# DLRM tower with a two-layer CIN: first loads packed and split over two queues, first VectorE and ScalarE work reordered

## What was changed

Identity and iota become one array (CONST), and the two halves of W0 and COMB become one array (w0). The small tables, w0 and the extra tables are issued by ScalarE instead of SyncE; SyncE keeps the ids, CONST, SELF and the extra ids, and then sends tile 1's small ids, the MLP weights and, after `part_l` has counted the first split of tile 0, W1 (layer 2's weights, 2496 KB). VectorE's memsets of X1 and XB move to its beginning, tile 0's extra one-hots move ahead of the tables' last split, and TensorE takes the first one-hot product ahead of the W0 mix. ScalarE splits the small tables ahead of making SEL. prepare_mlp moves from half-step 12 of tile 0 to before the first splits of tile 0, on both engines. The computation is unchanged. The diff, with the renamed arguments, an unchanged transpose's operand and parts of the host's packing cut:

```diff
@@ -72,7 +72,6 @@
 CONVERT_AT = 22
 LEAD_CONVERT_AT, LEAD_BUILD_AT = 14, (6, 6, 7, 8, 8, 9, 10, 10)
 H_AT = (5, 8, 12, 15)
-PREPARE_AT = 12
 
 MLP_FROM = 4
 MLP_INPUT_AT = (18, 20, 22, 24)
@@ -104,7 +103,7 @@
         engine.wait_ge(semaphore, value)
 
 
-def dlrm(nc, ids, sids, xids, tables, tsm, tsx, iota, sel, ident, w0a, w0b, comb, w1t, wt1, b1, wt2, b2, wt3, denset, y):
+def dlrm(nc, ids, sids, xids, tables, tsm, tsx, const, sel, w0, w1t, wt1, b1, wt2, b2, wt3, denset, y):
     ctx = ExitStack()
     with ctx:
@@ -114,7 +113,8 @@
             return ctx.enter_context(nc.semaphore(name))
 
         idx = sb("idx", [P, NT, NBIG], I32)
-        IOTA = sb("IOTA", [P, KT])
+        CONST = sb("CONST", [P, P + KT])
+        IDF, IOTA = CONST[:, 0:P], CONST[:, P:P + KT]
         X = sb("X", [P, 2, NBIG * D])
         X3 = sb("X3", [P, D, 3, F], BF16)
...
@@ -248,7 +247,7 @@
         m_filled, m_drained = sem("mlp_filled"), sem("mlp_drained")
         s_y = sem("y_stored")
 
-        NCONST, NWEIGHT = 3, 7
+        NCONST, NWEIGHT = 2, 7
         SPREAD = 16 * NB
 
         def step_pair(g):
@@ -319,24 +318,10 @@
         def _(sp):
             sp.dma_start(idx[:, :, :], ids.rearrange("p (t f) -> p t f", f=NBIG)).then_inc(idx_ready, 16)
             sp.dma_start(idxb[:, :], sids[0:1, :].partition_broadcast(P)).then_inc(idxb_ready, 16)
+            sp.dma_start(CONST[:, :], const).then_inc(s_in, 16)
             sp.dma_start(SELF, sel.rearrange("p (t m) -> p t m", m=P)).then_inc(s_in, 16)
-            sp.dma_start(IDF[:, :], ident).then_inc(s_in, 16)
-            sp.dma_start(IOTA[:, :], iota).then_inc(s_in, 16)
-            sp.dma_start(TS, tsm.rearrange("p (j s d) -> p j s d", j=KT, s=NS)).then_inc(s_ts, 16)
-            sp.dma_start(TSX, tsx.rearrange("p (j s d) -> p j s d", j=KT, s=NX)).then_inc(s_tx, 16)
             sp.dma_start(idxb_extra[:, :, :], xids.rearrange("o (t n) -> o t n", t=LEAD).partition_broadcast(P)
                          ).then_inc(idxbx_ready, 16)
-            for o, w in enumerate((w0a, w0b)):
-                sp.dma_start(W0S[:, o, :, :], w.rearrange("p (t h) -> p t h", h=HID)).then_inc(s_w0, 16)
-            sp.dma_start(COMB, comb.rearrange("p (t m) -> p t m", m=P)).then_inc(s_w0, 16)
-            sp.dma_start(WT2S[:, :, :], wt2.rearrange("(t p) m -> p t m", p=P)).then_inc(s_w, 16)
-            sp.wait_ge(s_zero, 1)
-            for r in (HH, LH, HL):
-                sp.dma_start(WTDS[r:r + DENSE, :], wt1[2 * P:2 * P + DENSE, :]).then_inc(s_w, 16)
-            sp.dma_start(WT3[:, :], wt3).then_inc(s_w, 16)
-            sp.dma_start(B1[:, :], b1).then_inc(s_w, 16)
-            sp.dma_start(B2[:, :], b2).then_inc(s_w, 16)
-            sp.dma_start(W1[:, :, :], w1t.rearrange("q (f h) -> q f h", h=HID)).then_inc(s_w1, 16)
 
             def small_ids(t):
@@ -363,8 +348,17 @@
                 sp.wait_ge(m_drained, place(c, UNITS - 1) + 1)
                 sp.dma_start(y[:, c * BC:(c + 1) * BC], YS).then_inc(s_y, 16)
 
+            small_ids(1)
+            sp.dma_start(WT2S[:, :, :], wt2.rearrange("(t p) m -> p t m", p=P)).then_inc(s_w, 16)
+            sp.wait_ge(s_zero, 1)
+            for r in (HH, LH, HL):
+                sp.dma_start(WTDS[r:r + DENSE, :], wt1[2 * P:2 * P + DENSE, :]).then_inc(s_w, 16)
+            sp.dma_start(WT3[:, :], wt3).then_inc(s_w, 16)
+            sp.dma_start(B1[:, :], b1).then_inc(s_w, 16)
+            sp.dma_start(B2[:, :], b2).then_inc(s_w, 16)
+            sp.wait_ge(part_l, 1)
+            sp.dma_start(W1[:, :, :], w1t.rearrange("q (f h) -> q f h", h=HID)).then_inc(s_w1, 16)
             sp.wait_ge(s_zero, 4)
-            small_ids(1)
             for n in range(NT):
                 if n == NT - 1:
                     sp.wait_ge(idxs_ready, NT)
@@ -522,31 +516,34 @@
                 A(WT2H[:, :, :], WT2S[:, :, :], ACT.Copy).then_inc(s_top, 1)
                 A(WTD[:, :], WTDS, ACT.Copy).then_inc(s_top, 1)
 
+            nc.scalar.dma_start(TS, tsm.rearrange("p (j s d) -> p j s d", j=KT, s=NS)).then_inc(s_ts, 16)
+            nc.scalar.dma_start(gflat[:, w0at:combat + (FULL + 1) * P], w0).then_inc(s_w0, 16)
+            nc.scalar.dma_start(TSX, tsx.rearrange("p (j s d) -> p j s d", j=KT, s=NX)).then_inc(s_tx, 16)
+            ts, tsx_flat = TS.rearrange("p j s d -> p (j s) d"), TSX.rearrange("p j s d -> p (j s) d")
+            tp = TP[0:VR, :, :, :, :].rearrange("p j s d x -> p (j s) d x")
+            tpx_flat = TPX[0:VR, :, :, :, :].rearrange("p j s d x -> p (j s) d x")
+            act.wait_ge(s_ts, 16)
+            A(tp[:, :, :, 0], ts, ACT.Copy).then_inc(ts_high, 1)
             act.wait_ge(s_in, 16 * NCONST)
-            A(SEL[:, :, :], SELF[:, 0:PT, :], ACT.Copy).then_inc(s_cst, 1)
+            A(IDB[:, :], IDF, ACT.Copy).then_inc(s_cst, 1)
             A(SELX[:, :], SELF[:, PT, 0:FX], ACT.Copy).then_inc(s_cst, 1)
-            A(IDB[:, :], IDF[:, :], ACT.Copy).then_inc(s_cst, 1)
-            act.wait_ge(s_ts, 16)
-            ts = TS.rearrange("p j s d -> p (j s) d")
-            tp = TP[0:VR, :, :, :, :].rearrange("p j s d x -> p (j s) d x")
-            A(tp[:, :, :, 0], ts, ACT.Copy).then_inc(ts_high, 1)
             act.wait_ge(ts_rest, 1)
             A(tp[:, :, :, 1], ts, ACT.Copy).then_inc(ts_mid, 1)
+            A(SEL[:, :, :], SELF[:, 0:PT, :], ACT.Copy).then_inc(s_cst, 1)
+            act.wait_ge(w0_summed, 1)
+            A(W0P[:, 1:PT, :], W0S[:, 0, 1:PT, :], ACT.Copy, scale=0.5).then_inc(w0_scaled, 1)
             act.wait_ge(s_tx, 16)
-            tsx_flat = TSX.rearrange("p j s d -> p (j s) d")
-            tpx_flat = TPX[0:VR, :, :, :, :].rearrange("p j s d x -> p (j s) d x")
             A(tpx_flat[:, :, :, 0], tsx_flat, ACT.Copy).then_inc(tx_high, 1)
+            copy_small(0, 0)
+            act.wait_ge(w0_mixed, 1)
+            A(W0P[:, 0, :], acc[0][:, 0:HID], ACT.Copy).then_inc(w0_scaled, 1)
             act.wait_ge(tx_rest, 1)
             A(tpx_flat[:, :, :, 1], tsx_flat, ACT.Copy).then_inc(tx_mid, 1)
-            act.wait_ge(w0_summed, 1)
-            A(W0P[:, 1:PT, :], W0S[:, 0, 1:PT, :], ACT.Copy, scale=0.5).then_inc(w0_scaled, 1)
-            act.wait_ge(w0_mixed, 1)
-            A(W0P[:, 0, :], acc[0][:, 0:HID], ACT.Copy).then_inc(w0_scaled, 1)
             act.wait_ge(w0_scaled, 2)
             A(W0H[:, 0:PT, :], W0P[:, :, :], ACT.Copy).then_inc(w0_high, 1)
-            copy_small(0, 0)
             copy_small(0, 1)
             copy_extra(0)
+            prepare_mlp()
             for k in range(len(FIRST_PARTS)):
                 first_part(0, k)
                 second_part(0, k)
@@ -569,8 +566,6 @@
                         first_part(n + 1)
                     if n + 1 < NT and h == split_at(n)[1]:
                         second_part(n + 1)
-                    if n == 0 and h == PREPARE_AT:
-                        prepare_mlp()
                     for c in range(CH):
                         if n < NT and h == 2 * H_AT[c] + 1:
...
@@ -708,42 +703,42 @@
                 TT(WTD[r, :], WTDS[r, :], WTD[r, :].bitcast(F32), ALU.subtract).then_inc(s_topl, 1)
 
             nc.vector.memset(WTDS, 0.0).then_inc(s_zero, 1)
+            nc.vector.memset(X1[:, :, 0, F:FX].bitcast(F32), 1.0).then_inc(s_zero, 1)
+            nc.vector.memset(X1[:, :, 1, F:FX].bitcast(F32), 0.0).then_inc(s_zero, 1)
+            nc.vector.memset(XB[:, :, :, :, :].bitcast(F32), 0.0).then_inc(s_zero, 1)
+            ts, tsx_flat = TS.rearrange("p j s d -> p (j s) d"), TSX.rearrange("p j s d -> p (j s) d")
+            tp = TP[0:VR, :, :, :, :].rearrange("p j s d x -> p (j s) d x")
+            tpx_flat = TPX[0:VR, :, :, :, :].rearrange("p j s d x -> p (j s) d x")
+            convert(0)
+            dve.wait_ge(ts_high, 1)
+            TT(ts, ts, tp[:, :, :, 0], ALU.subtract).then_inc(ts_rest, 1)
             dve.wait_ge(s_in, 16 * NCONST)
-            convert(0)
             for j in range(KT):
                 build(0, 0, j)
-            dve.wait_ge(ts_high, 1)
-            ts = TS.rearrange("p j s d -> p (j s) d")
-            tp = TP[0:VR, :, :, :, :].rearrange("p j s d x -> p (j s) d x")
-            TT(ts, ts, tp[:, :, :, 0], ALU.subtract).then_inc(ts_rest, 1)
-            dve.wait_ge(s_w0, 48)
+            dve.wait_ge(s_w0, 16)
             TT(W0S[:, 0, :, :], W0S[:, 0, :, :], W0S[:, 1, :, :], ALU.add).then_inc(w0_summed, 1)
             dve.wait_ge(ts_mid, 1)
             TT(tp[:, :, :, 2], ts, tp[:, :, :, 1], ALU.subtract).then_inc(ts_ready, 1)
             dve.wait_ge(tx_high, 1)
-            tsx_flat = TSX.rearrange("p j s d -> p (j s) d")
-            tpx_flat = TPX[0:VR, :, :, :, :].rearrange("p j s d x -> p (j s) d x")
             TT(tsx_flat, tsx_flat, tpx_flat[:, :, :, 0], ALU.subtract).then_inc(tx_rest, 1)
             convert_extra(0)
+            for j in range(KT):
+                build_extra(0, j)
             dve.wait_ge(tx_mid, 1)
```

(31 more changed lines are left out.)

## What the kernel has to compute

```python
def cin(x0, W0, W1):                      # x0: 2048 x 39 x 16
    h, outs = x0, []
    for W in (W0, W1):                    # 128 x (39*39), 128 x (39*128)
        Wr = W[:, :, 0].reshape(Hout, 39, h.shape[1])
        h = jnp.einsum('bfd,bqd,hfq->bhd', x0, h, Wr)
        outs.append(h)
    return jnp.sum(jnp.concatenate(outs, axis=1), axis=2)      # 2048 x 256

e = jnp.stack([tbl_f[ids[:, f]] for f in range(39)], axis=1)
h = jnp.concatenate([cin(e, W0, W1), dense_ctx], axis=1)       # 2048 x 272
h = jnp.maximum(h @ W_top1 + b_top1, 0.0)                      # 512
h = jnp.maximum(h @ W_top2 + b_top2, 0.0)                      # 256
y = h @ W_top3
```

## The kernel as it stood

| what | value |
|---|---|
| median of three runs | 898.69 us (897.97 to 899.65) |
| the profiled execution | 897.31 us, span 895.5 us |
| busy: PE, DVE, ACT, POOL | 806.6, 595.1, 525.6, 542.8 us |
| PE, busy tenths in 40 slices | 0338799999999999999999999999999999999998 |
| granted TensorE clock, tenths, same slices | 9759999999999999999999999999999999999999 |
| start of the first matmul of the main loop (ring, L809) | 59.80 us |
| second split of tile 1's embeddings begins (L428) | 90.84 us |
| prepare_mlp in tile 0: ACT L522, L523; DVE L706, L708 | 1.06, 0.62; 1.22, 0.68 us |

### One profiled run, no edit

The page is one execution under the profiler, slowest core; times in us unless marked ns, Lnnn a source line. Parts: engine busy times, 40 slices in busy tenths (PEclk is TensorE's granted clock), DMA queues, the critical chain, the costliest instruction groups (busy, mean ns, idle before and its releaser), DMA issues.

```text
span 895.5 us, 15615 instructions
## 1 busy us (share of the span) xinstructions
PE 806.6 (90%) x5830; PEld 651.1 (73%) x5830; DVE 595.1 (66%) x917; ACT 525.6 (59%) x1031; POOL 542.8 (61%) x485
## 2 busy tenths in 40 slices
PE   0338799999999999999999999999999999999998
PEld 0315468788787878786878787887878787878785
DVE  2658796767777676767685867677777767573311
ACT  3224665666657575747575756666665757574644
POOL 6778777777777777777777767676767400000000
PEclk9759999999999999999999999999999999999999
DMA  9420112120111111111111121211111101000000
GB/s 222 141 54 14 37 21 46 16 50 13 29 34 29 36 29 37 29 38 26 40 24 44 19 47 17 49 14 36 28 29 33 28 6 47 18 16 20 20 1 0
DMA packets 37417, 32.17 MB, mean 36 GB/s; under 512 B 17131, under 2 KB 33787, under 8 KB 37214
## 3 DMA queue, kind: packets, MB, share of 16 engines
q1 hardware_dynamic: 21950, 27.20, 10.6%
q0 software_dynamic: 15392, 3.97, 5.2%
HBM read 20.61 MB, written 0.01 MB: 23 GB/s over the span
## 4 chain that ended last, share of the span: by engine, by line
PE 66%; DVE 12%; ACT 8%; DMA 5%; SPq 4%; issue 4%; DVEq 0%; ACTq 0%
PE side_b L889 14%; PE acc L836 7%; PE acc L838 7%; PE acc L837 7%; PE ring L817 6%; SPq L350 4%; ACT Z L412 3%; DVE ZL L624 3%; DVE OH L652 3%; PE side_c L852 2%; DMA G<-comb 2%; DMA XB<-X 2%; PE side_a L883 2%; DVE ZH L616 2%; PE side_c L844 2%
## 5 line engine op out<-in xcount | busy, mean ns | idle before, releaser
L397 POOL DMA_INDIRECT X<-tbl,idx x481 | 542.6, 1128 | 163.1 <-issue 144.8
L412 ACT ACTIVATE Z<-ring 128x512 f32<-128x512 f32 (+1 forms) x416 | 248.2, 599 | 107.8 <-PE ring L817 49.4
L616 DVE CAST ZH<-Z 128x1024 fp32r<-128x1024 f32 x192 | 134.6, 701 | 165.1 <-ACT Z L412 163.3
L624 DVE TENSOR_TENSOR ZL<-Z,ZH 128x1024 fp32r<-128x1024 f32 x192 | 233.9, 1218 | 1.3
L836 PE MATMUL acc<-ZH,W0H 128*128 128x512 f32 x384 | 221.5, 577 | 10.4 <-DVE ZL L624 10.3
L889 PEld LDWEIGHTS side_b<-G,W 128*128 128x128 f32 x1248 | 153.6, 192 | 7.3
L817 PE MATMUL ring<-XT,SEL 117*128 117x512 bf16 x384 | 155.1, 406 | 0.0
L889 PE MATMUL side_b<-G,W 128*128 128x128 f32 x1248 | 154.1, 275 | 0.0
L838 PE MATMUL acc<-ZH,W0L 128*128 128x512 f32 x384 | 152.1, 396 | 0.0
L837 PE MATMUL acc<-ZL,W0H 128*128 128x512 f32 x384 | 151.5, 395 | 0.0
L836 PEld LDWEIGHTS acc<-ZH,W0H 128*128 128x128 f32 x384 | 75.8, 198 | 23.2 <-DVE ZL L624 20.7
(11 more groups left out here) (127 smaller groups left out, 1068.4 us busy)
## 6 DMA issues: line engine op xcount, KB each, us to landing
XB<-X SPq DMA_DIRECT2D x512, 20.0 KB
idxb<-sids SPq DMA_DIRECT2D x16, 512.0 KB, 3.9
X<-tbl,idx POOLq DMA_INDIRECT x481, 6.7
W<-w1t SPq DMA_DIRECT2D x1, 2496.0 KB, 13.8
idxb_extra<-xids SPq DMA_DIRECT2D x1, 960.0 KB, 18.9
G<-sel SPq DMA_DIRECT2D x1, 526.5 KB
G<-w0a SPq DMA_DIRECT2D x1, 512.0 KB, 11.9
G<-w0b SPq DMA_DIRECT2D x1, 512.0 KB, 14.0
```

Of the source, the lines that this page charges most:

```text
L397: nc.gpsimd.indirect_dma_start(out=X[:, t % 2, f * D:(f + 1) * D], out_offset=None, in_=tables[f], in_offset=bass.IndirectOffsetOnAxis(ap= ...
L412: A(Z[0:rows, zslots(g).start + k, :], ring[u % BANKS][0:rows, :], ACT.Square).then_inc(z_done, 1)
L616: nc.vector.tensor_copy(ZH[:, slots(g), :], Z[:, zslots(g), :]).then_inc(zh_done, 1)
L624: TT(ZL[:, slots(g), :], Z[:, zslots(g), :], ZH[:, slots(g), :].bitcast(F32), ALU.subtract).then_inc(zl_done, 1)
```

## Measured

Change in run time: -1.1%.

The kernel after takes 888.12 us (median of four runs, 887.81 to 892.41) against 899.17 us for the kernel before beside it (897.97 to 901.35): a ratio of 0.9885, with a 95% interval of 0.9849 to 0.9921. By the ratio it is faster by about 10 us.

What follows compares the result with a forecast made beforehand. Set-up before tile 0, not TensorE, was taken as the bound; tile 1's gathers allow at most 9 us, less 2 for their slower pace, leaving about 7: 891.5 us, range 888.5 to 895.0.

Steps and rivals of the forecast that it cites:

- The set-up and not TensorE bounds the start, and a start that is won is kept: Before tile 0: set-up delays the first matmul to 59.80 us; an earlier start stays won unless something else holds tiles 0-1.
- VectorE's list ends near 38 us, and tile 0's gathers then set the loop's start, at 51.7 us: Ahead of the loop: tile 0's last gather, issued at 39.70 us, lands at 46.4; first matmul 5.3 us later, 8.1 earlier.
- The preparation costs tile 0 about 3 us of TensorE: In tile 0: without the MLP's preparation there, a TensorE stall of some 3 us goes.
- Tile 1's gathers cap the gain, at about 7 us: At tile 1's split: last gather lands near 81.9 against 90.84 us; at most 9 us, less 2 for slower gathers.
- the sum had 83.9: Tile 1's split: last gather issued at 75.18 us, landing of 6.7 to near 81.9, plus 2 for slower gathers.
- W1's load on top of the last gathers, and late constants, could make it slower: Before the loop: W1's 2.5 MB delay tile 0's gathers, constants the one-hots; no earlier start, about 901 us; slower: 0.04.

Runs made afterwards that it cites:

- the five other variants of the kernel after: Kernel after with XB's memset late: 890.15 us; whole tail back: 894.13; tile 0's ids loaded first: 889.05; tile 1's gathers held: 895.13; ScalarE's loads held: 889.87.

## Review

### Why the prediction was right about the direction, and short by 3 us

The main cause of the gain is that the serial list of set-up work on VectorE, ahead of the main loop, got shorter, above all at its end: a memset of 4.33 us and a wait of 3.6 us for tile 1's small ids, which could only be sent after that memset, left the path. With these two moves alone put into the kernel before, and no load or queue touched, it took 890.45 us instead of 898.99 (ratio 0.9912, 0.9886 to 0.9938), and the loop's first matmul moved from 59.80 to 51.48 us. With both moves taken back from the kernel after, 894.13 us were measured, ratio 0.9954 (0.9940 to 0.9969): that is all that the packed loads, the second queue and the rest give without them. So these two moves are worth 0.69 to 0.88% of the 1.15%. That the rest adds to them is read from the traces alone; the intervals of the times with the two moves alone and with everything overlap. The whole change measured 888.12 us, ratio 0.9885 (0.9849 to 0.9921), against a forecast of 891.5.

- The set-up and not TensorE bounds the start, and a start that is won is kept: right, up to the gathers. TensorE's busy time stayed at 806 us, and from the split of tile 1's embeddings to the end every kernel tried took 804 to 807 us. Only VectorE did not stand still all the time before W0's last part landed: it waited 7.66 us for it, from 18.9 us on.
- VectorE's list ends near 38 us, and tile 0's gathers then set the loop's start, at 51.7 us: this step failed, in two sizes that partly cancelled. The list ended at 42.58 us. The MLP's preparation, 1.21 + 0.68 us, was named as saved inside tile 0, but not as added to the list. And the one-hots of tile 0 had to wait until 20.11 us for the constants (CONST and SELF), which were there at 8.6 us before; W0 had landed at 17.5 us (16.2 us after its issue at 1.33), but its sum stood behind the one-hots and began at 22.62. The gathers were no limit there: the last of tile 0 was issued at 40.61 us and was being split at 43.99, so it landed within 3.4 us and not the 6.7 that the forecast took from the median over all gathers. So the list and not the gathers set the start, at 49.27 us: 10.5 us were won where 8.1 were forecast.
- The preparation costs tile 0 about 3 us of TensorE: borne out. From the first matmul to where tile 1's split is asked for (its start less its wait for a gather), tile 0 took 31.0 us before and 28.1 after, with TensorE's granted clock back at full speed about equally early (a mean of 0.81 and 0.86 from 7 to 14 us behind the loop's start). With the two moves alone put into the kernel before, which also prepares inside tile 0, it took 32.8 us; in the five other variants of the kernel after 29.1 to 29.5.
- Tile 1's gathers cap the gain, at about 7 us: the mechanism was right and its size off. Tile 1's split waits 3.91 us for the last gather after the change; holding only these gathers back by 6 us, with the loop's start unchanged, moved the split by 6.15 us and the time to 895.13 us. But the split began at 81.33 us, where the sum had 83.9: the landing took 2.33 us and not 6.7 (4.4 us less), while the last gather was issued 3.8 us later than before, where 2 were forecast. Of these 3.8 us, 2.9 are the slower pace that the forecast put at 2 (37.1 us from tile 1's first gather to its last, instead of 34.2). The other 0.9 it had left out: the ids landed later with a second queue beside them, so the first gather began 3.1 us later, and tile 1's first one still 0.9 later (41.86 us instead of 40.95).
- W1's load on top of the last gathers, and late constants, could make it slower: not borne out. W1 was issued at 44.84 us, when tile 0's last gather was already being split, and landed in 8.9 us, long before tile 1's last gather. The constants did come late, and the one-hots of tile 0 began at 20.11 us instead of 9.32, but the loop started 10.5 us earlier all the same.

What the second queue does can be told by sizes. The ids landed 5.8 us after their issue instead of 2.6, and the wait for the constants ended at 20.1 us instead of 8.6, while the small tables were used at 11.6 instead of 15.7 and W0 landed at 17.5 instead of 26.5. The traffic became little faster: 278 to 295 GB/s between 4 and 8 us before, 293 to 319 after. It was dealt out in another order. By the Trainium skill, "DMA: Bandwidth & Descriptors", section "Issuing engines are not separate DMA queues", DMAs started by different engines run on the same 16 DMA engines and interleave; the traces agree, with the ids' 2.6 against 5.8 us. When ScalarE's loads were held until the ids had landed, the ids took 2.8 us again, but the small tables were used at 22.1 us and the loop began at 54.4, and the time, 889.87 us, was no better.

A later start of the loop was absorbed at tile 1 by about 3 us, though the wait there was 3.91 us: 5.1 us later with the memset put back gave 2.1 us at the split, and 8.2 us later with both moves put back gave 5.4. The missing 1 us is TensorE's clock. The first 14 us of tile 0, after the change and with tile 1's gathers held back (from and to, length, busy time and number of instructions of PE, PEld, DVE, ACT and POOL, granted clock, DMA share, GB/s):

```profile
49.27:56.27 7.00, 4.96 (x10) 1.78 (x11) 5.12 (x11) 3.14 (x6) 5.32 (x6) 0.50 0.71 278
56.27:63.27 7.00, 7.00 (x55) 4.27 (x53) 5.73 (x9) 3.29 (x7) 5.63 (x5) 0.86 0.07 6
...
49.16:56.16 7.00, 5.03 (x10) 1.79 (x11) 5.11 (x11) 3.14 (x6) 5.67 (x5) 0.50 0.65 265
56.16:63.16 7.00, 7.00 (x50) 4.49 (x48) 4.46 (x7) 2.47 (x5) 5.47 (x6) 0.63 0.07 7
```

The loop starts at the lower level of the clock (0.50, 1.2 GHz). A matmul of the second and third pass with W0 takes 0.63 us there and 0.39 to 0.40 at full speed (2.4 GHz). The last of them at 0.63 us began 8.4 us behind the loop's first matmul after the change, and 10.5 to 10.6 us behind it in the five other variants of that kernel; so tile 0 took 28.1 us up to its wait after the change and 29.1 to 29.5 in those five. TensorE had been as busy in both traces above (4.96 and 5.03 us of the first 7), and why the clock rose earlier in one is not shown. In the trace with the memset late the granted clock reads 1.00 all through tile 0, though its matmuls took 0.63 us as well; so there the durations are the better sign of the clock.

What stays open: which of the smaller parts (the packing, the second queue, the order of the table splits) makes up the rest of the 0.46% that was left with both moves taken back, beside the preparation.

### What to carry to other kernels

In a straight set-up list, worked off in program order, each entry delays all behind it, so first move what needs no input to the front, and send early what a later entry waits for: here one memset and one load were most of the gain. When such a list has been shortened, look for the next producer in line before counting the rest as won; here GpSimd's gathers, untouched by the change, took the path over at the second tile. The second queue was here a choice of what arrives first and hardly more bandwidth (293 to 319 GB/s instead of 278 to 295): list what each engine waits for first, and what lands later for it.

### What the runs showed of the hardware that was not expected

- A load issued 2.8 us later was there 10.5 us later. The small tables (500 KB on ScalarE's queue), issued at 0.74 us, were used at 11.57, as soon as they were there; issued at 3.54 us, behind SyncE's loads of ids, constants and extra ids, they were used at 22.12.
- A small load was not a quick one with others under way: 15.5 KB took 4.7 us from issue to landing, where 248 KB had taken 2.6 us with one queue.
- The gathers' landing time was no constant: a median of 6.7 us over the kernel before and 4.6 us over the kernel after, and 2.33 us for the one that the path waited for. The median was of little use for that one.
- TensorE's clock did not come back at a fixed time: with the loop's start at 49.27 and 49.16 us in two variants, and TensorE as busy up to then, the granted clock of the second 7 us was 0.86 in one and 0.63 in the other, and tile 0 took 28.1 and 29.2 us.
